# Features are stored by channel, and their transposition and the B and C rows move from the features stage to the ordering stage

**Trace summary.** The page is one execution under the profiler, slowest core; times in us unless marked ns, Lnnn a source line. Parts: engine busy times, 40 slices in busy tenths (PEclk is TensorE's granted clock), DMA queues, the critical chain, the costliest instruction groups (busy, mean ns, idle before and its releaser), DMA issues. The chain is left out here.

```text
span 10408.8 us, 99031 instructions
## 1 busy us (share of the span) xinstructions
PE 6393.8 (61%) x25556; PEld 3883.1 (37%) x25556; DVE 6407.5 (62%) x11785; ACT 3653.5 (35%) x6526; POOL 3290.1 (32%) x3283
## 2 busy tenths in 40 slices
PE   0299998314444555881399997314444555776999
PEld 0144444213333333330144444213333333334876
DVE  4888980424555666885888950424555667998333
ACT  1122222743433334662122222643333334555211
POOL 0000001676766773000000001676776773001000
PEclk9999998555555556995699998555555557997999
DMA  4111111647776654332111112647776554333542
GB/s 124 55 34 40 42 31 58 227 137 181 222 211 159 147 131 109 117 110 53 56 36 37 44 30 64 219 137 188 216 211 160 146 133 106 104 104 96 111 106 66
DMA packets 878349, 1186.20 MB, mean 114 GB/s; under 512 B 291612, under 2 KB 713473, under 8 KB 875425
## 3 DMA queue, kind: packets, MB, share of 16 engines
q1 hardware_dynamic: 680644, 776.13, 25.1%
q0 software_dynamic: 162240, 366.93, 14.4%
q10 hardware_dynamic: 35245, 40.60, 1.4%
HBM read 694.90 MB, written 546.15 MB: 119 GB/s over the span
## 5 line engine op out<-in xcount | busy, mean ns | idle before, releaser
L617 PE MATMUL ps_c<-padded,taps 96*96 96x392 f32 x4608 | 1573.1, 501 | 29.1 <-ACT gate L665 29.1
L617 PEld LDWEIGHTS ps_c<-padded,taps 96*96 96x96 f32 x4608 | 754.0, 166 | 793.0 <-issue 753.4
L857 POOL MEMSET padding<- 128x2304 int32 x2 | 4.0, 2018 | 2736.4 <-POOLq L716 2736.4
L1045 PE MATMUL ps_coef_up<-ident,coef_up 128*96 128x128 f32 x1152 | 313.4, 428 | 733.6 <-ACT coef_up L1215 672.0
L1147 POOL DMA_INDIRECT mid_wf<-rows_up,rec_up x576 | 583.3, 1013 | 325.1 <-DVE rows_up L1185 182.2
L1139 POOL DMA_INDIRECT wf_up<-mid_wf,rec_up x576 | 597.3, 1037 | 231.4 <-issue 156.1
L1286 POOL DMA_INDIRECT parents_down<-mid_hidden,rec_down x576 | 609.8, 1059 | 180.6 <-issue 137.2
L1295 POOL DMA_INDIRECT mid_hidden<-rows_down,rec_down x576 | 592.9, 1029 | 195.1 <-issue 168.9
L1045 PE MATMUL ps_base_down<-ident,base_down 128*96 128x128 f32 x1152 | 313.9, 428 | 547.7 <-DVE base_down L1341 547.7
L673 ACT ACTIVATE uT<-ps_c,w_conv_b 96x392 f32<-96x392 f32 x256 | 135.4, 578 | 1419.3 <-PE ps_c L617 1419.3
L1179 DVE TENSOR_TENSOR_SCAN scanT_up<-coefT_up,scanT_up,ps_base_up 96x256 f32<-96x256 f32 x576 | 397.6, 730 | 358.3 <-PE ps_base_up L1045 337.7
(11 more groups left out here) (512 smaller groups left out, 16029.0 us busy)
## 6 DMA issues: line engine op xcount, KB each, us to landing
mid_wf<-wf_w_w SPq DMA_DIRECT2D x98, 1536.0 KB, 6.1
mid_sorted<-sorted_up SPq DMA_DIRECT2D x288, 384.0 KB, 3.0
sorted_down<-mid_sorted SPq DMA_DIRECT2D x288, 384.0 KB, 4.1
bands_gp<-mid_band_rows SPq DMA_DIRECT2D x48, 840.0 KB, 6.5
mid_nat<-nat SPq DMA_DIRECT2D x128, 300.1 KB
nat_w_w<-mid_nat SPq DMA_DIRECT2D x98, 392.0 KB
nat_in_o<-mid_nat SPq DMA_DIRECT2D x98, 392.0 KB, 4.1
mid_gate<-gate ACTq DMA_DIRECT2D x128, 294.0 KB, 2.6
```

The costliest lines, as they stand in the source:

```text
L617: last = pe.matmul(f["ps_c"][slot][0:HALF, h, 0:TILE], s.taps[:, h * TAPS + tap, :], f["padded"][:, h, m * TROWS + tap // 3:m * TROWS + ta ...
L1045: last = pe.transpose(bank[0:HALF, h, j * 128:(j + 1) * 128], src[:, j, h * HALF:(h + 1) * HALF], s.ident[:, :])
```

**Starting point.**

| what | value |
|---|---|
| time, median of 3 | 10428.62 us (10411.84 to 10438.24) |
| the profiled execution: its own time, span | 10410.65 us, 10408.8 us |
| PE busy (matmul) | 6393.8 us, 61% |
| PE weight loads (overlap the matmuls) | 3883.1 us, 37% |
| DVE busy | 6407.5 us, 62% |
| ACT busy | 3653.5 us, 35% |
| POOL busy | 3290.1 us, 32% |
| HBM traffic | 694.90 MB read, 546.15 MB written |

**Reference program.**

```python
B, HH, WW, C = (8, 56, 56, 96)
DEPTH = 2
D_IN = 192
R = 12
...
def _layer(x, p, tree):
    bfs_idx, bfs_par = tree
    xn = _ln(x, p['norm1_w'], p['norm1_b'])
    xz = xn @ p['in_proj_w'].T
    xs, z = jnp.split(xz, 2, axis=-1)
    xs = conv_3x3_depthwise(xs, p['conv_w']) + p['conv_b']
    u = jax.nn.silu(xs).reshape(Bn, L, D_IN)
    x_dbl = u @ p['x_proj_w'].T
    dts = jax.nn.softplus(x_dbl[..., :R] @ p['dt_proj_w'].T + p['dt_proj_b'])
    Bs, Cs = (x_dbl[..., R:R + 1], x_dbl[..., R + 1:R + 2])
    A = -jnp.exp(p['A_log'][:, 0])
    w = jnp.exp(dts * A)
    feat = dts * Bs * u
    Hh = _tree_scan(feat, w, bfs_idx, bfs_par)
    y = (Cs * Hh + p['Ds'] * u).reshape(Bn, HH, WW, D_IN)
    y = _ln(y, p['out_norm_w'], p['out_norm_b']) * jax.nn.silu(z)
    x = x + y @ p['out_proj_w'].T
    h = _ln(x, p['norm2_w'], p['norm2_b'])
    h = jax.nn.gelu(h @ p['fc1_w'].T + p['fc1_b'], approximate=False)
    return x + h @ p['fc2_w'].T + p['fc2_b']
for i in range(DEPTH):
    tree = _mst_bfs(x)          # minimum spanning tree of the pixel grid, breadth-first order
    x = _layer(x, pl, tree)
```

**Change tried.** The features stage stores u as it stands, by channel, and one product gives the low-rank rows with B and C (14 rows); the per-tile transposition, the separate B and C matmuls and two of three ScalarE copies go. The ordering stage loads u by channel, transposes it into PSUM, copies it to pixel rows, uses these for the feature and stores them in `nat` for the output stage. The step product gets two more columns that pass B and C through; a small copy keeps them in SBUF for both later uses. A tile's pixels are dealt to partitions in runs of four, for the tables as well. The loop is cut after 28 turns in place of 31.

```diff
+LOW = R + 2
+STEP_COLS = D_IN + 2
...
             for m, it, pair, slot in tiles(img):
+                sp.wait_ge(s.u_ready, after(it))
+                sp.dma_start(uT_t[bass.ds(it - first, 1)].squeeze(0), f["uT"][slot][:, :, :]).then_inc(s.feat_stored[slot], 16)
                 sp.wait_ge(s.rows_copied, after(it))
-                sp.dma_start(nat_t[bass.ds(it - first, 1)].squeeze(0), f["nat"][slot][:, :, :]).then_inc(s.feat_stored[slot], 16)
                 sp.dma_start(low_t[bass.ds(it - first, 1)].squeeze(0), f["low"][slot][:, :]).then_inc(s.feat_stored[slot], 16)
...
-        def to_rows(m, it, pair, slot):
+        def lowered(m, it, pair, slot):
             pe.wait_ge(s.u_ready, after(it))
             pe.wait_ge(s.rows_copied, after(it - 1))
             for h in range(2):
-                pe.matmul(f["ps_x"][0:R, 0:TILE], w["x_proj"][:, h, 0:R], f["uT"][slot][:, h, :], start=h == 0, stop=h == 1)
-            for j in range(SUBS):
-                for h in range(2):
-                    pe.matmul(f["ps_bc"][0:SUB, 2 * j:2 * j + 2], f["uT"][slot][:, h, j * SUB:(j + 1) * SUB],
-                              w["x_proj"][:, h, R:R + 2], start=h == 0, stop=h == 1)
-                for h in range(2):
-                    last = pe.transpose(f["ps_r"][0:SUB, j // 2, (j % 2) * D_IN + h * HALF:(j % 2) * D_IN + (h + 1) * HALF],
-                                        f["uT"][slot][:, h, j * SUB:(j + 1) * SUB], s.ident[0:HALF, 0:HALF])
+                last = pe.matmul(f["ps_x"][0:LOW, 0:TILE], w["x_proj"][:, h, :], f["uT"][slot][:, h, :], start=h == 0, stop=h == 1)
             last.then_inc(s.rows_ready, 1)
...
         def features(m, it, pair, slot):
             act.wait_ge(s.conv_ready, after(it))
             act.wait_ge(s.rows_ready, after(it - 2))
+            act.wait_ge(s.feat_stored[slot], stored(2 * pair))
...
         def rows(m, it, pair, slot):
             act.wait_ge(s.rows_ready, after(it))
             act.wait_ge(s.feat_stored[slot], stored(2 * pair))
-            nat = f["nat"][slot]
-            act.activation(f["low"][slot][:, :], f["ps_x"][0:R, 0:TILE], ACT.Copy)
-            act.activation(nat[:, :, D_IN:D_IN + 2], f["ps_bc"][0:SUB, 0:2 * SUBS].rearrange("p (j k) -> p j k", j=SUBS), ACT.Copy)
-            act.activation(nat[:, :, 0:D_IN].rearrange("p (a b) k -> p a b k", a=2),
-                           f["ps_r"][0:SUB, :, 0:2 * D_IN].rearrange("p a (b k) -> p a b k", b=2), ACT.Copy).then_inc(s.rows_copied, 1)
+            act.activation(f["low"][slot][:, :], f["ps_x"][0:LOW, 0:TILE], ACT.Copy).then_inc(s.rows_copied, 1)
...
-MIDWAY = 31
+MIDWAY = 28
...
-        nat_t = s.nat.rearrange("(t j p) k -> t p j k", j=OSUB, p=128)
-        wf_t = s.wf[0:N, :].rearrange("(t j p) k -> t p j k", j=OSUB, p=128)
+        uT_t = s.uT.rearrange("(h c) (t n) -> t c h n", h=2, n=OTILE)
+        nat_t = s.nat.rearrange("(t p j) k -> t p j k", j=OSUB, p=128)
+        wf_t = s.wf[0:N, :].rearrange("(t p j) k -> t p j k", j=OSUB, p=128)
...
                 if t >= 3:
-                    sp.wait_ge(s.feat_ready, first + t - 2)
-                sp.dma_start(v["low"][t % 3][0:R, :], low_t[t]).then_inc(s.weights_from[t % 3], 16)
-                sp.dma_start(v["nat"][t % 3][:, :, :], nat_t[t]).then_inc(s.weights_from[t % 3], 16)
+                    sp.wait_ge(s.u_flipped, first + t - 2)
+                sp.dma_start(v["low"][t % 3][0:LOW, :], low_t[t]).then_inc(s.weights_from[t % 3], 16)
+                sp.dma_start(v["uT"][t % 3][:, :, :], uT_t[t]).then_inc(s.weights_from[t % 3], 16)
...
                 if t + 2 < OTILES:
                     load(t + 2)
+                sp.wait_ge(s.nat_ready, first + t + 1)
+                sp.dma_start(nat_t[t], v["nat"][t % 3][:, :, :]).then_inc(s.nat_stored[t % 3], 16)
                 sp.wait_ge(s.feat_ready, first + t + 1)
...
                 for j in range(OSUB):
-                    last = pe.matmul(v["ps_dt"][t % 2][:, j // 2, (j % 2) * D_IN:(j % 2 + 1) * D_IN],
-                                     v["low"][t % 3][:, j * 128:(j + 1) * 128], w["dt_proj"][:, :], start=True, stop=True)
+                    last = pe.matmul(v["ps_dt"][t % 2][:, j // 2, (j % 2) * STEP_COLS:(j % 2 + 1) * STEP_COLS],
+                                     v["low"][t % 3][:, j::OSUB], w["dt_proj"][:, :], start=True, stop=True)
                 last.then_inc(s.dt_ready, 1)
+                if t >= 1:
+                    pe.wait_ge(s.nat_ready, first + t)
+                for j in range(OSUB):
+                    for h in range(2):
+                        c = (j % 2) * D_IN + h * HALF
+                        last = pe.transpose(v["ps_u"][:, j // 2, c:c + HALF], v["uT"][t % 3][:, h, j::OSUB],
+                                            s.ident[0:HALF, 0:HALF])
+                last.then_inc(s.u_flipped, 1)
...
+                    act.activation(by_bank(soft[:, :, :]), steps, ACT.Abs).then_inc(s.soft_part, 1)
+                    act.activation(by_bank(s.bc_rows[:, t, :, :]), step_rows[:, :, :, D_IN:STEP_COLS], ACT.Copy)
+                    act.activation(by_bank(v["step"][t % 2][:, :, :]), steps, ACT.Relu).then_inc(s.relu_ready, 1)
+                    act.wait_ge(s.u_flipped, first + t + 1)
+                    if t >= 3:
+                        act.wait_ge(s.feat_ready, first + t - 2)
+                        act.wait_ge(s.nat_stored[t % 3], 16 * so_far(t - 3, 3))
+                    act.activation(by_bank(v["nat"][t % 3][:, :, :]), v["ps_u"][:, :, 0:2 * D_IN].rearrange("p a (b k) -> p a b k", b=2),
+                                   ACT.Copy).then_inc(s.nat_ready, 1)
...
-                    ins = stt(v["wf"][t % 2][:, j, D_IN:2 * D_IN], n[:, j, 0:D_IN], n[:, j, D_IN:D_IN + 1], step[:, j, :],
+                    ins = stt(v["wf"][t % 2][:, j, D_IN:2 * D_IN], n[:, j, :], s.bc_rows[:, t, j, 0:1], step[:, j, :],
                               ALU.mult, ALU.mult)
...
-                    link_all(stt(yr[:, j, :], yr[:, j, :], n[:, j, D_IN + 1:D_IN + 2], n[:, j, 0:D_IN], ALU.mult, ALU.add)
+                    link_all(stt(yr[:, j, :], yr[:, j, :], s.bc_rows[:, t, j, 1:2], n[:, j, 0:D_IN], ALU.mult, ALU.add)
```

More of the change, by code:

```diff
@@ L549 @@
 PAD = HW + 2
-NAT = D_IN + 4
+LOW = R + 2
+STEP_COLS = D_IN + 2
 def features_block_parts(nc, s, layer):
@@ L557, in features_block_parts @@
     xn_t = s.xn.rearrange("(t j p) k -> t p j k", j=SUBS, p=SUB)
-    nat_t = s.nat.rearrange("(t j p) k -> t p j k", j=SUBS, p=SUB)
+    uT_t = s.uT.rearrange("(h c) (t n) -> t c h n", h=2, n=TILE)
     gate_t = s.gate.rearrange("(h c) (t n) -> t c h n", h=2, n=TILE)
@@ L648, in tensor_part @@
                     convolved(*all_tiles[m + 1])
-                to_rows(*all_tiles[m])
+                lowered(*all_tiles[m])
     def scalar_part(act):
@@ L705, in make_features @@
     for n, shape in (("xn_rows", [SUB, SUBS, C]), ("xnT", [C, TILE]), ("gate", [HALF, 2, TILE]), ("uT", [HALF, 2, TILE]),
-                     ("low", [R, TILE]), ("nat", [SUB, SUBS, NAT])):
+                     ("low", [LOW, TILE])):
         f[n] = [sb(f"{n}_{k}", shape) for k in range(2)]
     f["padded"] = sb("padded", [HALF, 2, PAD, PAD])
-    f["ps_x"], f["ps_bc"] = ps("ps_x", [128, 512]), ps("ps_bc", [128, 512])
+    f["ps_x"] = ps("ps_x", [128, 512])
     f["ps_c"] = [ps(f"ps_c{k}", [128, 2, 512]) for k in range(2)]
@@ L736, in _ @@
         def _(pe):
-            pe.wait_ge(s.feat_blank, 4 * (layer + 1))
+            pe.wait_ge(s.feat_blank, 2 * (layer + 1))
             tensor_part(pe)
@@ L741, in _ @@
         def _(act):
-            act.wait_ge(s.feat_blank, 4 * (layer + 1))
+            act.wait_ge(s.feat_blank, 2 * (layer + 1))
             scalar_part(act)
@@ L749, in _ @@
             pool.memset(f["padded"][:, 1], 0.0).then_inc(s.feat_blank, 1)
-            for slot in range(2):
-                pool.memset(f["nat"][slot][:, :, D_IN:NAT], 0.0).then_inc(s.feat_blank, 1)
         @block.vector
@@ L768, in sb @@
         return [ctx.enter_context(nc.sbuf_tensor(f"{name}{k}_w{layer}", shape, F32)) for k in range(count)]
-    return {"low": sb("low_in", [R + 1, OTILE], 3), "nat": sb("nat_w", [128, OSUB, NAT], 3),
+    return {"low": sb("low_in", [LOW + 1, OTILE], 3), "uT": sb("uT_w", [HALF, 2, OTILE], 3),
+            "nat": sb("nat_w", [128, OSUB, D_IN], 3),
+            "ps_u": ctx.enter_context(nc.psum_tensor(f"ps_u_w{layer}", [128, 2, 512], F32)),
             "soft": sb("soft", [128, OSUB, D_IN], 2), "step": sb("step_w", [128, OSUB, D_IN], 2),
@@ L835, in _ @@
                 sp.wait_ge(s.wf_stored[k], 16 * so_far(OTILES - 1 - (OTILES - 1 - k) % 2, 2))
+            for k in range(3):
+                sp.wait_ge(s.nat_stored[k], 16 * so_far(OTILES - 1 - (OTILES - 1 - k) % 3, 3))
             for k in range(2):
@@ L885, in by_bank @@
             def by_bank(buf):
-                return buf[:, :, :].rearrange("p (a b) k -> p a (b k)", a=2)
+                return buf.rearrange("p (a b) k -> p a b k", a=2)
```

(35 more changed lines are left out.)

**Estimate beforehand.** Features was taken to end on TensorE, ordering on GpSimd's scatters. Removed work of 244 us plus some 12 us at image ends, about 256 us off, with 8 us given back in ordering, led to 10180 us, range 10130 to 10250.

**After the run.** New time over old: 0.9697, so faster.

The changed kernel takes 10113.13 us (median of 3, 10086.55 to 10130.04) against 10428.62 us; the ratio is 0.9697, 95% interval 0.9657 to 0.9736. Its profiled execution took 10086.55 us, the span is 10084.7 us, 324.1 us under the one before.

A forecast was written before the change was run, and what follows sets the result against it.

The forecast's parts named there:

- main mechanism: Features stage: TensorE's B and C matmuls and transposition go, 1.91 us a tile, 244 us over 64 tiles and two layers.
- The features stage ends on TensorE: Late in the features stage, both layers: TensorE busy 50 of 50 us at clock 1.00, VectorE's tree work already over.
- The term that failed: At each of 16 image ends TensorE waits for ScalarE's last copies; the 0.78 us copy goes, some 12 us in all.
- The ordering stage takes the work back at almost no price: Ordering stage ends on GpSimd's scatters; turns of some 8.3 us may delay second scatters, 8 us taken for both layers.
- The feared stretch of the turn: Ordering loop: transfers or single PSUM buffer make turns 14 us, second scatters some 150 us later; about 10480 us; slower 0.04.

**Why the prediction was right in its main mechanism and wrong in its size.**

**What made the kernel faster.** TensorE's B and C matmuls and transpositions in the features stage, with the ScalarE copies behind them, stood on the path that ends that stage, in steady tiles and again, at a higher price, at the end of every image. The features stages of both layers went from 2706.8 to 2386.8 us, 320 us of the 324 us between the two profiled spans. With this work put back into the changed kernel, its results unread, they took 2706.5 us: the whole gain is this work. Most of it is TensorE's: with its matmuls and transpositions alone put back the stages grew by 274.8 us, with the two ScalarE copies alone by 50.4 us (one trace each).

**The features stage ends on TensorE: right.** The tree building on VectorE ended 216 and 293 us ahead of TensorE in the two layers before, and ends 56 and 140 us ahead in the changed kernel; so VectorE's trees would be the limit of the first layer's stage once TensorE has lost another 56 us (an estimate from these ends). A steady tile went from 15.35 to 13.44 us, by exactly the 1.91 us that had been read between the end of the low-rank product and the next taps. Six cycles of each of 16 images: 183 us.

**The term that failed: the end of an image.** The prediction added up what goes: 1.91 us of TensorE for every one of the eight tiles of an image, and one 0.78 us copy for the image's end, a figure read in a steady tile, where the copy runs beside the taps. But an image has only six steady cycles; the last two tiles' work stands behind the last taps, in a chain with ScalarE. There the prediction takes off 2 times 1.91 and 0.78, 4.6 us; measured were 7.84 us in the mean (12.25 to 4.41), some 52 us more over 16 images. The step that failed is this term: the price of a steady tile was taken for the drain too. In an image that was followed step by step, three things make the difference:

- The last tile's block took 3.73 us and not 1.91. The granted clock there was 0.53, near the lower level of 1.2 GHz; a group of four B and C matmuls took 0.71 us at it and 0.43 us at the full clock one tile earlier. The Trainium skill (TensorE: Matmul & The Clock Gate, HAM oscillation) tells of a matmul kernel that waits for a DMA longer than each burst of matmuls takes, and whose array is back at its half clock for every next burst. The trace agrees in that the fall comes back, at each of the 14 ends followed by another image, for 4.7 to 8.0 us; it differs in the pause, as the longest wait in the end followed here is 1.52 us, with TensorE busy for 8.69 of 11.72 us, so shorter waits than those were enough. In the changed kernel this stretch is gone, and the rest of the image's end ran at 1.00. The clock falls behind it instead, in the next image's projection (0.66 from 733 to 738 us), and for less time: over both features stages it was at the lower level for 348 us before and for 206 us now.
- TensorE waited twice for ScalarE, 1.50 and 1.52 us, and not once. The waits are 0.67 and 0.78 us now. With ScalarE's two copies alone put back into the changed kernel, the end of an image took 5.91 us in place of 4.41.
- The block of the last tile but one took 2.15 us to its very end, with no taps behind it to overlap.

Steady cycles and image ends make 309 of the 320 us of the features stages. Of the remaining 11 us, 3 lie behind the last image of each layer, up to the first scatter, where the ends are 8.8 and 9.6 us shorter; 8 lie in projection and first taps. There the clock differs from image to image (23.88 to 28.89 us for the same first taps before), and no share is claimed for the change.

**The ordering stage takes the work back at almost no price: right in size, not in the way.** The prediction took 8 us for both layers, on the ground that the longer turns might hold up VectorE's slot part and with it the second scatters. From the first scatter to the last it was 3.8 and 4.0 us longer, but nothing was held up: the turn came out at 8.0 us where 8.3 was worked out, the last scatter of the first set was done at 1892.5 us and VectorE's last feature of the 28 turns already at 1858.6 us, from where VectorE sat idle for 40.09 us until the scattered records came in (37.14 us before). GpSimd's wait between its two sets stayed (33.3 and then 33.7 us in the first layer), the first set took 264.1 us in place of 266.0, and the second took 264.7 us in place of 259.4; the other layer is alike. So the 8 us are luck: what was added lies in the second set itself, and why is open. The feared stretch of the turn by transfers or by the single PSUM buffer did not come: the transfers went up to 297 GB/s at a share of 0.90. How much room there was showed when three more ScalarE copies were put into every turn: the loop grew to 9.3 us a turn, and the stage by 7 us a layer.

**The sum with the failed term put right:** 183 us in steady cycles, 125 us at the image ends (16 times 7.84), 8 us less for the ordering stage: 300 us. With the 11 us of the rest of the features stages it is some 311 us; the medians differ by 315, and the runs of the changed kernel lie between 10086.55 and 10130.04 us. What would have led there before the run is a look at the timeline of one image end, where the waits, the second block and the slow matmuls stand in plain sight, and not only at a steady tile.

**What to carry to other kernels.**

A software pipeline has a steady part and a drain: read both from the timeline, and count how often the drain occurs before multiplying a steady price by the number of tiles. Work that is hidden or cheap in the steady state is paid in full at the drain, together with the waits of its readers and, as here where TensorE thins out, at its lower clock. Work moved into a loop that runs beside a longer chain of another engine is free up to the room that this chain leaves; read the room from both ends, as here the 34 us between VectorE's last feature and the last scatter of the first set.

**What had not been expected of the hardware.**

- TensorE's clock fell at the image ends although no wait of the engine in the end followed here was longer than 1.52 us: 8.69 of 11.72 us busy, granted clock 0.79 over the end and 0.53 in its last 5.25 us. With TensorE's B and C matmuls and transpositions alone put back into the changed kernel, where the waits are 0.67 and 0.78 us, it fell as well, in the middle of the last tile's transpositions.
- A longer end can be paid again behind it. With only ScalarE's two copies put back into the changed kernel the ends grew by 24 us and the projections that follow by 30 us, one of them 39.16 us at a granted 0.80 where one of the changed kernel took 35.88 us at 0.90. It is no rule: in the kernel before, with ends of 12.25 us, the projections took 35.91 us in the mean, less than the 36.97 us in this run with ends of 5.91 us.
- ScalarE's copies overlap a little when they follow one another: with three more in every turn of the ordering loop, three of 0.81 us took 2.22 us.
